# Attention denominators: one row copied out, inverted four to a partition and spread again by small transfers

### What is the reference?

```python
# x: (4, 256, 64, 64); n = 4096
q = einsum('oc,bcn->bon', wq, xf) + bq      # 32 rows
k = einsum('oc,bcn->bon', wk, xf) + bk
v = einsum('oc,bcn->bon', wv, xf) + bv      # 256 rows
attn = softmax(einsum('bdi,bdj->bij', q, k), axis=-1)
x = einsum('bcj,bij->bci', v, attn) + x
# then layer 1: 3x3 convolutions, spectral transform, channel attention, upsampling, 1x1 convolution
```

### Which lines change?

The sum over partitions is made from two float32r products (a high and a low part that GpSimd prepares in the group's own, already used, columns of the queries), one before and one behind the weighted values of the next group's first tile, in place of one float32 product behind them. VectorE copies one row of the result (1x512) to SBUF. SyncE writes it to DRAM, reads it back as 128x4, VectorE inverts those four columns in tile 6 of the next group, and SyncE writes them back and reads them as a row spread to 128 partitions. The output operations move from tiles 1 to 4 to tiles 12 to 15. GpSimd sums 12 tiles instead of 13 (tile 5 goes to VectorE), and the maxima end one tile sooner. The pieces of the weights are numbered anew: four of them are empty, and the last two of a group stand behind the group's sum. The last group of an image stays as it was.

```diff
@@ -62,6 +62,8 @@
 ND = D_ST2 + P
 D_PART = ND // 4
 U_STEP = 192
+W_STEPS = 12
+PIECES = 12 + (U_P // U_STEP) * W_STEPS
 
 
 TH, TW = 4, W + 2
@@ -95,13 +97,14 @@
 M_PER_GROUP = NT + 1 + 1
 M_PER_IMAGE = 1 + (NCH - 1) * M_PER_GROUP + 1
 PAIRS = NCH * QT // 2
-MAX_TILES = 27
-MAX_AT = [(2 if t in (7, 11, 15, 19, 23) else 1) if 0 < t <= MAX_TILES else 0 for t in range(NT)]
-POOL_TILES = tuple(range(5, 30, 2))
+MAX_TILES = 26
+MAX_AT = [(2 if t in (7, 11, 13, 17, 21, 25) else 1) if 0 < t <= MAX_TILES else 0 for t in range(NT)]
+POOL_TILES = tuple(range(7, 30, 2))
 NPT = len(POOL_TILES)
-
-
-def build(nc, x, weights, weights2, consts, brow, d_store, out):
+RECIP_TILE, OUT_TILE = 6, 12
+
+
+def build(nc, x, weights, weights2, consts, brow, d_store, r_store, out):
     ctx = ExitStack()
     with ctx:
         def sb(name, cols, dt=F32):
@@ -129,6 +132,7 @@
         bscaled = sb("bscaled", 5)
         knorm = sb("knorm", 2 * QT * 8)
         acc = sb("acc", CHUNK)
+        rden = sb("rden", 2 * QT)
         attn = acc[:, 0:P]
         stat = sb("stat", 8)
         ps = ctx.enter_context(nc.psum_tensor("ps", [P, 8, CHUNK], F32))
@@ -212,7 +216,10 @@
         f_ready, f_free = sem("f_ready"), sem("f_free")
         s_ready, p_used, p_full, p_lo = (sem(n) for n in ("s_ready", "p_used", "p_full", "p_lo"))
         o_scaled, o_free = sem("o_scaled"), sem("o_free")
-        den_p, den_f, den_s = (sem(n) for n in ("den_p", "den_f", "den_s"))
+        den_p, den_f, den_s, den_hi, den_mm, den_lo, den_i = (
+            sem(n) for n in ("den_p", "den_f", "den_s", "den_hi", "den_mm", "den_lo", "den_i"))
+        row_out, row_in, inv_out, inv_in = (sem(n) for n in ("row_out", "row_in", "inv_out", "inv_in"))
+        grp = lambda b, g: b * (NCH - 1) + g
         used_all = lambda b: 4 + (b + 1) * (NCH * NT)
         m_base = lambda b, g: b * M_PER_IMAGE + 1 + g * M_PER_GROUP
         border, pad_h, pad_l, d_in = (sem(n) for n in ("border", "pad_h", "pad_l", "d_in"))
@@ -343,20 +350,58 @@
             with sp.Fori(1, NCH // 2) as c2:
                 load(0, c2)
             move_queries(0)
-            for i in range(4):
-                if i:
-                    sp.wait_ge(dp_lo, i)
+            taps = weights[:, W_L:W_L + 3 * U_P].rearrange("p (d c) -> p d c", d=3)
+
+            def stage_d(i):
+
                 sp.dma_start(stage[:, STG:STG + D_PART], weights2[:, i * D_PART:(i + 1) * D_PART]).then_inc(dp_in, 16)
-            sp.wait_ge(dp_lo, 4)
-            for a, z in enumerate((whi, wlo)):
-                sp.dma_start(d_store[a], f(z[:, W_L:W_L + ND])).then_inc(d_kept, 16)
-            taps = weights[:, W_L:W_L + 3 * U_P].rearrange("p (d c) -> p d c", d=3)
-            for i in range(U_P // U_STEP):
-                if i:
-                    sp.wait_ge(u_lo, 6 * i)
+
+            def stage_taps(i):
+
                 sp.dma_start(stage[:, STG:STG + 3 * U_STEP].rearrange("p (d c) -> p d c", d=3),
                              taps[:, :, i * U_STEP:(i + 1) * U_STEP]).then_inc(u_in, 16)
+
+            def next_weights(piece):
+
+                if piece in (1, 3, 5):
+                    sp.wait_ge(dp_lo, piece // 2 + 1)
+                    stage_d(piece // 2 + 1)
+                elif piece == 7:
+                    sp.wait_ge(dp_lo, 4)
+                    for a, z in enumerate((whi, wlo)):
+                        sp.dma_start(d_store[a], f(z[:, W_L:W_L + ND])).then_inc(d_kept, 16)
+                    stage_taps(0)
+                elif 12 <= piece < PIECES - 1 and (piece - 12) % W_STEPS == W_STEPS - 1:
+                    i = (piece - 12) // W_STEPS + 1
+                    sp.wait_ge(u_lo, 6 * i)
+                    stage_taps(i)
+
+            def spread_rows(b, g):
+
+                k = 16 * grp(b, g) + 16
+                sp.wait_ge(m_free, m_base(b, g) + M_PER_GROUP + 2)
+                sp.dma_start(r_store[0:1, :], acc_z[0:1, :]).then_inc(row_out, 16)
+                sp.wait_ge(row_out, k)
+                sp.dma_start(rden[:, 0:QT], r_store[0, :].rearrange("(p q) -> p q", q=QT)).then_inc(row_in, 16)
+                sp.wait_ge(den_i, grp(b, g) + 1)
+                sp.dma_start(r_store[1, :].rearrange("(p q) -> p q", q=QT), rden[:, QT:2 * QT]).then_inc(inv_out, 16)
+                sp.wait_ge(inv_out, k)
+                sp.dma_start(acc_z, r_store[1:2, :].to_broadcast([P, CHUNK])).then_inc(inv_in, 16)
+
+            stage_d(0)
+            for g in range(NCH - 1):
+                for piece in range(g * (NPT + 1), g * (NPT + 1) + NPT - 1):
+                    next_weights(piece)
+                spread_rows(0, g)
+                for piece in (g * (NPT + 1) + NPT - 1, g * (NPT + 1) + NPT):
+                    next_weights(piece)
             sp.wait_ge(d_kept, 32)
+
+            def spread_all(b):
+
+                with sp.Fori(0, NCH - 1) as g:
+                    spread_rows(b, g)
+
             for b in range(B - 1):
                 load_d(b)
                 store(b, 0)
@@ -374,6 +419,7 @@
                 for c2 in range(2, NCH // 2):
                     load(b + 1, c2)
                 move_queries(b + 1)
+                spread_all(b + 1)
             load_d(B - 1)
             with sp.Fori(0, NCH // 2) as c2:
                 store(B - 1, c2)
@@ -546,11 +592,16 @@
                     last = pe.matmul(o, vhi_t[:, t, ch], lo, start=False, stop=(t == NT - 1))
                 last.then_inc(p_used, 1)
 
-            def denominators(b, g, bank):
-
-                pe.wait_ge(den_s, b * (NCH - 1) + g + 1)
-                pe.wait_ge(m_free, m_base(b, g) + NT + 2)
-                pe.matmul(ps[:, bank, :], f(sel[:, :]), acc_p, start=True, stop=True).then_inc(m_ready, 1)
+            def denominators(b, g, part):
+
+                z = q_st[:, bass.ds(g * CHUNK, CHUNK)]
+                if part == 0:
+                    pe.wait_ge(den_hi, grp(b, g) + 1)
+                    pe.wait_ge(m_free, m_base(b, g) + NT + 2)
+                    pe.matmul(ps[:, 6, :], sel[:, :], z, start=True, stop=False).then_inc(den_mm, 1)
+                else:
+                    pe.wait_ge(den_lo, grp(b, g) + 1)
+                    pe.matmul(ps[:, 6, :], sel[:, :], z, start=False, stop=True).then_inc(m_ready, 1)
 
             def last_denominators(b):
 
@@ -581,8 +632,9 @@
                     weigh(t, n, bank)
                 if not last_group:
                     scores(g + 1, 2, n0 + NT)
+                    denominators(b, g, 0)
                     weigh(0, n + 1, 2 - bank, b * (2 * NCH) + 2 * g + 1)
-                    denominators(b, g, 6)
+                    denominators(b, g, 1)
 
             def half_conv(o, w0, c, taps):
 
@@ -1236,13 +1288,17 @@
                 px = bass.ds(g * CHUNK, CHUNK)
                 if step == 0:
                     dve.wait_ge(m_ready, m_base(b, g) + M_PER_GROUP)
-                    dve.reciprocal(acc_z, ps[:, 6, :]).then_inc(m_free, 1)
+                    dve.tensor_copy(acc_z[0:1, :], ps[0:1, 6, :]).then_inc(m_free, 1)
+                    return
+                if step == 5:
+                    dve.wait_ge(row_in, 16 * grp(b, g) + 16)
+                    dve.reciprocal(rden[:, QT:2 * QT], rden[:, 0:QT]).then_inc(den_i, 1)
                     return
                 c = (step - 1) // 2
                 o = ps[:, bank + c, :]
                 if step % 2:
                     dve.wait_ge(p_used, (b * NCH + g) * NT + NT + 4)
-                    dve.wait_ge(m_free, m_base(b, g) + M_PER_GROUP + 2)
+                    dve.wait_ge(inv_in, 16 * grp(b, g) + 16)
                     dve.tensor_tensor(o, o, acc_z, ALU.mult).then_inc(o_scaled, 1)
                 else:
                     dve.wait_ge(o_scaled, k + c + 1)
@@ -1265,14 +1321,17 @@
 
             def attend(b, g, bank, next_last=False):
 
-                for t in range(5, NT):
+                for t in range(OUT_TILE + 4, NT):
                     tile(b, g, t, False, next_last)
                 tile_0 = (b * NCH + g + 1, ALL if next_last else MINE)
                 low(2, *tile_0)
                 output_rows(b, g, bank, 0)
-                for t in range(1, 5):
+                for t in range(1, OUT_TILE + 4):
                     tile(b, g + 1, t, next_last)
-                    output_rows(b, g, bank, t)
+                    if t == RECIP_TILE:
+                        output_rows(b, g, bank, 5)
+                    if t >= OUT_TILE:
+                        output_rows(b, g, bank, t - OUT_TILE + 1)
 
             heads = lambda z: z.rearrange("p (a c) -> p a c", c=P // 8)
 
@@ -1499,13 +1558,13 @@
                 value_rows_lo(b, NCH - 1, 1, 3)
                 for t in range(1, 3):
                     low(t, b * NCH, MINE)
-                for t in range(1, 5):
+                for t in range(1, OUT_TILE + 4):
                     tile(b, 0, t)
                 with dve.Fori(0, NCH // 2 - 1) as g2:
                     attend(b, 2 * g2, 0)
                     attend(b, 2 * g2 + 1, 2)
```

(35 more changed lines are left out.)

### Where does the old version spend its time?

One profiled execution on the slowest core, in us unless ns is written; L12 is line 12 of the kernel. 1 busy time (PEld: TensorE's weight loads), 2 busy tenths in 40 slices (PEclk: granted clock), 3 DMA queues, 4 the chain that ended last, 5 costly groups with the idle time before them and its releaser, 6 DMA issues.

```text
span 2918.8 us, 44764 instructions
## 1 busy us (share of the span) xinstructions
PE 2806.9 (96%) x13896; PEld 2306.1 (79%) x13896; DVE 2513.5 (86%) x3948; ACT 1520.1 (52%) x2727; POOL 1475.5 (51%) x1459
## 2 busy tenths in 40 slices
PE   9899999999999999999999999999999999999999
PEld 8677777798877777779887777777988777777797
DVE  8789888887888988888788888888878888889887
ACT  5455555534655555553465555555346555555534
POOL 4677776660255555556035555554604555556460
PEclk9999999999999999999999999999999999999999
DMA  2200000100300000010030000001012000000101
GB/s 88 77 5 4 9 4 1 38 17 1 127 1 1 0 0 0 1 54 1 16 112 1 0 0 0 0 1 54 1 43 84 1 0 0 0 0 1 54 1 58
DMA packets 25078, 62.42 MB, mean 21 GB/s; under 512 B 2658, under 2 KB 4964, under 8 KB 23652
## 3 DMA queue, kind: packets, MB, share of 16 engines
q1 hardware_dynamic: 24932, 60.57, 6.1%
HBM read 36.77 MB, written 20.64 MB: 20 GB/s over the span
## 4 chain that ended last, share of the span: by engine, by line
PE 76%; DVE 15%; issue 4%; ACT 2%; POOL 2%; DMA 0%; DVEq 0%; ACTq 0%; SPq 0%; POOLq 0%
PE ps L545 14%; PE ps L544 14%; PE ps L546 14%; PE ps L400 8%; PE ps L407 7%; PE ps L388 6%; PE ps L390 5%; PE ps L389 5%; DVE ring L1108 2%; DVE stage L1239 2%; DVE acc L1136 1%; DVE vlo L1108 1%; DVE mx L1146 1%; DVE mx L1141 1%; PE ps L414 1%
## 5 line engine op out<-in xcount | busy, mean ns | idle before, releaser
L957 ACT ACTIVATE ring<-ps 128x512 fp32r<-128x512 f32 x1024 | 613.8, 599 | 925.4 <-PE ps L400 902.8
L545 PE MATMUL ps<-ring,vlo 128*128 128x512 f32 x2048 | 817.4, 399 | 0.0
L546 PE MATMUL ps<-ring,vhi 128*128 128x512 f32 x2048 | 815.5, 398 | 0.0
L544 PE MATMUL ps<-ring,vhi 128*128 128x512 f32 x2048 | 815.5, 398 | 0.0
L1108 DVE TENSOR_TENSOR ring<-ps,ring 128x512 fp32r<-128x512 f32 (+1 forms) x1080 | 731.7, 678 | 58.4 <-ACT ring L988 24.7
L1700 POOL TENSOR_TENSOR stage<-stage,ring 128x512 f32<-128x512 f32 x336 | 433.4, 1290 | 355.5 <-DVE ring L1108 354.4
L958 ACT ACTIVATE ps<-ps 128x512 f32<-128x512 f32 x1024 | 607.2, 593 | 0.0
L1141 DVE TENSOR_REDUCE mx<-ps 128x1 f32<-128x512 f32 x896 | 598.5, 681 | 3.3 <-issue 3.3
L1136 DVE TENSOR_TENSOR acc<-ps,acc 128x512 f32<-128x512 f32 x596 | 411.0, 690 | 165.0 <-ACT ps L958 163.5
L546 PEld LDWEIGHTS ps<-ring,vhi 128*128 128x128 f32 x2048 | 388.7, 190 | 94.0
L544 PEld LDWEIGHTS ps<-ring,vhi 128*128 128x128 f32 x2048 | 391.4, 191 | 89.6 <-issue 1.0
(11 more groups left out here) (257 smaller groups left out, 4359.9 us busy)
## 6 DMA issues: line engine op xcount, KB each, us to landing
image<-x SPq DMA_DIRECT2D x32, 512.0 KB, 4.9
out<-stage SPq DMA_DIRECT2D x64, 256.0 KB, 3.5
vhi<-d_store SPq DMA_DIRECT2D x4, 1888.0 KB, 7.4
vlo<-d_store SPq DMA_DIRECT2D x4, 1888.0 KB, 11.6
qk<-qk SPq DMA_DIRECT2D x48, 64.0 KB, 1.9
stage<-weights SPq DMA_DIRECT2D x4, 472.0 KB, 3.4
d_store<-whi SPq DMA_DIRECT2D x1, 1888.0 KB, 6.0
d_store<-wlo SPq DMA_DIRECT2D x1, 1888.0 KB, 10.8
```

The costliest lines, as they stand in the source:

```text
L544: pe.matmul(o, vhi_t[:, t, ch], hi, start=(t == 0), stop=False)
L545: pe.matmul(o, vlo_t[:, t, ch], hi, start=False, stop=False)
L546: last = pe.matmul(o, vhi_t[:, t, ch], lo, start=False, stop=(t == NT - 1))
L957: act.activation(prob[:, (t + 2) % 4, 0, :], ps[:, 4 + t % 2, :], ACT.Exp)
```

### How fast was the old version?

| | |
|---|---|
| time, median of 3 | 2925.0 us (2921.11 to 2925.17) |
| the profiled execution's own time | 2920.63 us |
| its span in the profile | 2918.8 us |
| mean granted TensorE clock | 0.988 |
| TensorE busy | 2806.9 us (96%) |
| VectorE busy | 2513.5 us (86%) |
| ScalarE busy | 1520.1 us (52%) |
| GpSimd busy | 1475.5 us (51%) |
| chain that ended last | PE 76%, DVE 15%, issue 4%, ACT 2%, POOL 2% |

### What was expected?

TensorE was taken to set the time. Gains of 41 + 35 + 11 = 87 us, less 8 us and 20 us given back, made net 59 us: 2866 us, between 2838 and 2898 us.

### What happened to the run time?

Faster: a run takes 1.4% less time than it did.

The changed kernel takes 2881.32 us (median of 4 runs, 2881.07 to 2881.51) against 2923.06 us in the same session (4 runs, 2920.52 to 2925.17): a ratio of 0.9858, 95% interval 0.984 to 0.9875. That is 41.7 us less.

The account below looks back on a forecast made before the run.

Parts of the forecast that it names:

- gains of 87 us: Forecast gains: 41 us of TensorE stops, 35 us of clock and 11 us from the single-pass products.
- costs of 28 us: Forecast time given back: 8 us of waiting for GpSimd and 20 us at VectorE's output operations and loop jump.
- the wait for GpSimd: Before the second new product TensorE waits for GpSimd's 3.8 us chain: 0.3 us, 8 us in all.
- two terms for the reciprocal: At group ends: 41 us of TensorE waits, and 35 us of clock lost nearly all at these boundaries.
- Stops for the reciprocal: At a group's end TensorE stands 1.71 us while the reciprocal holds its bank; 41.1 us in 24 boundaries come back.
- The clock: TensorE's granted clock falls after such stops; mean 0.988 over the span, 35 us lost, counted as a gain.
- One float32 product replaced by two faster ones: At group ends, single-pass products save 0.4 us a boundary, 11 us; waiting for GpSimd gives back 8 us.
- Output operations and the loop's jump: VectorE's output operations in tiles 12 to 15, with the jump right behind, cost about 0.7 us a boundary, 20 us.
- The small transfers: The four small transfers have six tiles, 11 us, for each pair of them, and stay hidden.

### Why the forecast had the right direction and too much of the gain

**The main cause.** The gain comes from the 128x512 reciprocal, 3.35 us on VectorE at each of 28 inner group ends. At 24 of them it held the bank that TensorE's next product of maxima needed; at the other four, ahead of an image's last group, it held up the splitting that frees the way for the scores. With that reciprocal alone replaced by a copy (the division left out), the kernel before went from 2923.1 to 2855.3 us, 67.8 us less. Two costs, of GpSimd's longer chain and of VectorE's loop jump, took 46.5 us back, and two smaller parts gave some more:

| part | us | shown by |
|---|---|---|
| the long reciprocal leaves VectorE | -67.8 | a copy in its place, in the kernel before |
| the weights' pieces leave gaps | -12.2 | the pieces alone, in the kernel before |
| two products and GpSimd's longer chain | +25.8 | one float32 product, in the changed kernel |
| VectorE's loop jump | +20.7 | the loop written out, in the changed kernel |
| all the rest, without a run of its own | -8.3 | the difference to the total |
| total | -41.8 | 2923.1 to 2881.3 us |

The lengths of the groups account for the rest. The jump is the one back to the start of VectorE's loop over pairs of groups, two in each image. Its 20.7 us are not all new: in the first image of the kernel before, the two groups with a jump took 66.9 and 65.8 us where their neighbours took 64.5 us, 3.7 us together. And an inner group takes 62.0 us in the changed kernel with both costs taken out, 62.2 us in the kernel before with the copy. That is 0.2 us in each of 24 groups, about 5 us: the maxima that end a tile sooner save 0.55 us a group, while the output operations cost 1.3 us at tiles 13 and 16 where they had cost 0.95 us at their old place.

The forecast summed gains of 87 us and costs of 28 us to a net of 59 us; 41.8 us were measured. Its largest miss is the wait for GpSimd. That the total still came this near is in part luck: the pieces' 12.2 us were not in the sum, and two terms for the reciprocal were wrong in opposite directions.

**Stops for the reciprocal, forecast 41 us: the right mechanism, the size too small.** The profile's 41.1 us of waits are gone. They are counted from modelled ends of products, and only at 24 of the ends. By the starts of the products, 2.0 us in tile 1 became nothing at those 24 ends, and 1.5 us at the other four: about 54 us.

**The clock, forecast 35 us on top: far too much.** The forecast took the mean granted clock of 0.988 for time that would come back, "nearly all of it, I take it, at these boundaries". The clock did rise, to 0.995, but behind the reciprocal a fall had cost little. Two groups of the kernel before show it, one with no fall of the clock and one with a fall (the stretch from one group's end to the next, its us, busy us by engine, PEclk):

```profile
921.50:986.00 64.50, 61.91 (x260) 48.19 (x259) 58.09 (x91) 34.82 (x64) 34.12 (x27) 1.00 0.00 0
1773.40:1838.20 64.80, 62.80 (x261) 49.66 (x260) 58.34 (x91) 34.80 (x64) 34.14 (x27) 0.97 0.00 0
```

A clock of 0.97 over 64.8 us is about 1.9 us lost to TensorE (3% of it), yet the group took only 0.3 us more. It is the same in all 13 such groups without a jump, some 4 us in all. Right behind the reciprocal VectorE had work piled up, and TensorE would have stood for it in tiles 3 to 6 anyway (1.1 us); running slower, it stood there no more. The forecast's 41 + 35 = 76 us lies near the 67.8 us that the reciprocal cost because the first term was too small and the second too large.

In the changed kernel the clock's fall was not so cheap. Two groups with a jump, with a fall and without, and one with neither:

```profile
1028.20:1094.60 66.40, 63.17 (x260) 49.43 (x260) 56.43 (x92) 34.78 (x64) 34.00 (x28) 0.97 0.03 5
1744.80:1809.40 64.60, 61.65 (x259) 48.28 (x259) 56.33 (x92) 34.79 (x64) 34.00 (x28) 1.00 0.03 5
1809.40:1872.30 62.90, 61.36 (x259) 48.35 (x259) 56.24 (x92) 34.80 (x64) 34.04 (x28) 1.00 0.03 4
```

The group with the fall took 1.8 us more, of which its longer stop is 0.3 us: there TensorE had nothing to wait for behind the stop, and nearly all of the slow stretch was added.

**One float32 product replaced by two faster ones, forecast a gain of 11 us and a wait of 8 us: the gain held, the wait was 36 us, and together they have the wrong sign.** The forecast had 3 us gained in the two steps together, and 25.8 us were lost. The float32 product cost TensorE 0.4 us more a group end than plain products would, so the 11 us are right; but the waits at the two new products cost 1.3 to 1.6 us an end, or 36 us at 1.3 us for each of 28 (an estimate), in place of 8 us. The forecast summed GpSimd's steps to 3.8 us, named the handoffs and then priced them at nothing: they are 0.25 to 0.27 us each, and the chain takes 4.6 us. It also looked only at the second product, while the first waits too (0.34 us beside 0.45 us in the group that was looked at).

**Output operations and the loop's jump, forecast 20 us together: too small, and by half another reason.** The jump alone is 20.7 us, and the output operations cost 0.35 us a group more than at their old place, some 10 us. The forecast knew a gap of 2.19 us at the jump from the first image, and took it for all; but before the change the loops of images 2 to 4 had no gap at all, and the profile's 3.3 us of such idle time on the maxima's line are two gaps, both in the first image. After it there are eight of them, 11.0 us on VectorE.

**The weights' pieces, not forecast at all: 12.2 us.** In the first group of the first image GpSimd sat 9.47 us for a load of weights that SyncE had issued right behind two writes of earlier weights to DRAM (at 99.48, 99.86 and 100.43 us), and TensorE stood 9.52 us. With the pieces renumbered GpSimd has 11 us of other sums between, and neither stop is there; which of the empty pieces and the new order does it was not separated. The row was in the waits (one stop of 9.5 us, the longest of all) and was passed over.

**The small transfers: right.** They stay hidden: in the trace VectorE never waits for them.

### What carries over to other kernels?

Take what one long instruction costs from a kernel in which it is replaced by a cheap one, and don't take the clock's mean for time that comes back on top of the stops. What a fall costs is read from groups with and without it: 0.3 us where TensorE would have waited anyway, 1.5 us where it would not. When a chain on a slow engine comes to stand just ahead of the bottleneck engine, count the handoffs between its steps: three of 0.26 us and one more place to wait turned a saving of 3 us into a loss of 26 us. After a change that adds instructions to a loop, compare the instruction loads and the idle time put down to "issue": they can come in without any data dependence.

### What was not expected of the hardware?

VectorE's loop of 358 recorded instructions a pass ran through three images without a load of instructions, and its jump cost nothing; with 362, each of its passes had loads (98 packets in place of 67 on that queue) and all eight jumps a gap of 1.3 to 1.6 us. Length is not the whole of it: beginning 60 instructions later, the longer loop again ran without loads in images 2 to 4 (70 packets) and the gaps were gone there, while in the first image, which had gaps in all three kernels, they grew to 3.82 and 3.55 us. So where a loop lies counts. The Trainium skill, page "Runtime: NRT & Kernel Launch", section "Instruction fetch mechanics", says that an engine's instruction memory is filled in sequential blocks, and that a taken branch whose target is not in the window that it holds waits for that block to be fetched. The traces agree as to the stall and to its dependence on place. Why the first image's loop behaves otherwise was not shown.

A reciprocal of 128x512 took 3.35 us where a copy of that size took 0.68 us, and one of 128x4 took 0.17 us. The page "VectorE: DVE Perf Modes" of the Trainium skill, section "Walkthrough: the 8-slice pipeline in each mode", says that the reciprocal is an iterated division with a repeat count of 8. The trace's ratio between the two durations is 4.9 and not 8; it agrees only in kind, in that the operation takes several times as long as a copy for each column.

A copy of a single row, 1x512, took 0.68 us, as long as one of 128x512: what was saved in columns counted, not what was saved in partitions.
